# Graph sums of the first batch ahead of the up weight's turning, and the third weight's preparation spread over the first steps of the FFN

## The diff under test

All four graph sums of batch 0 are taken ahead of the up weight's turning, and its first four chunks go from VectorE to ScalarE for evacuation. VectorE adds the rows of tiles 4 to 7 only after it has rounded tile 0. Graph tiles 8 and 9 are summed in step 0 and tiles 10 to 15 in step 1 (before: 8 to 11 in step 0 and 12 to 15 in step 1). The down weight's rounding and signs start later in steps 0 and 1, and are cut finer; its turning goes from the end of step 1 to the four quarters of step 2, two chunks each, all evacuated by ScalarE (before: four by each engine). The column sums of the down weight (L885, and the two VectorE instructions on them) go from the end of step 2 and the start of step 3 into step 3. Two buffers get other places: the inner rows of tile 2 and the transposed sums of tile 0.

```diff
@@ -208,7 +208,7 @@
 
     def by_scalar(k):
 
-        return k < NW or k >= 2 * NW and k % 2 == 1
+        return k < NW + 4 or k >= 2 * NW
 
     const, gam_ld, wqk_ld, late = (sem(n) for n in ("identity_loaded", "gamma_loaded", "wqk_loaded", "hadamard_fp8_weight_loaded"))
     cset = sem("ones_set")
@@ -231,7 +231,11 @@
 
     def h0(t):
 
-        return HA if t == 0 else HB if t == 1 else H0[:, t % 2, :, :]
+        return HA if t in (0, 2) else HB if t == 1 else H0[:, t % 2, :, :]
+
+    def zt(t):
+
+        return Z0 if t == 0 else ZT
 
     def sum_bank(i):
 
@@ -239,7 +243,7 @@
 
     def turn_bank(k):
 
-        return ps[:, 4 + (k % 4 if k < 2 * NW else (k - 2 * NW) % 3), :]
+        return ps[:, 4 + k % (4 if k < 2 * NW else 2), :]
 
     def turned_ctx(eng, b):
 
@@ -265,6 +269,7 @@
     early = Arena(mem, base + 4 * I)
     H1, HA = early.take([IT, P]), early.take([IT, P])
     YC, HQ = early.take([4, 512]), early.take([4, 512])
+    Z0 = HQ[:, 0:2, :].rearrange("p n (a b) -> p n a b", a=4)
     assert early.at <= a.at
     OT = a.take([S])
     MX = a.take([2, G, TB])
@@ -543,32 +548,32 @@
             act.wait_ge(ws_ok, 2)
             ternary(1, (0, 1))
             ternary(1, (2, 3))
+            evacuate(1, range(4))
             act.wait_ge(ab, 1)
-            magnitudes(2, (0,))
             deviations(0)
-            magnitudes(2, (1, 2, 3))
+            magnitudes(2, range(4))
 
             def between(i, c):
 
                 if (i, c) == (0, 0):
                     deviations(1)
+                elif (i, c) == (0, 2):
                     act.wait_ge(ws_ok, 3)
-                elif (i, c) == (0, 1):
-                    weight_rounded(2, (0, 1))
-                elif (i, c) == (0, 2):
+                    weight_rounded(2, (0,))
+                elif (i, c) == (0, 3):
+                    weight_rounded(2, (1,))
+                elif (i, c) == (1, 0):
                     weight_rounded(2, (2, 3))
-                elif (i, c) == (0, 3):
+                elif (i, c) == (1, 1):
                     weight_signs((0, 1))
-                elif (i, c) == (1, 0):
+                elif (i, c) == (1, 2):
                     weight_signs((2, 3))
-                elif (i, c) == (1, 1):
+                elif (i, c) == (1, 3):
                     deviations(2)
-                elif i == 1:
-                    evacuate(2, (2 * c - 3,))
-                    if c == 3:
-                        evacuate(2, (5, 7))
-                elif (i, c) == (2, 1):
-                    deviations(3)
+                elif i == 2:
+                    if c == 1:
+                        deviations(3)
+                    evacuate(2, (2 * c, 2 * c + 1))
 
             def quantise(k, c):
 
@@ -604,7 +609,7 @@
                 for c in range(4):
                     if trans:
                         act.wait_ge(zt_ps, 4 * (i - 2) + c + 1)
-                        act.activation(ZT[:, c % 2, :, :], TBk.rearrange("p (a b) -> p a b", a=4), ACT.Copy).then_inc(zt_ok, 1)
+                        act.activation(zt(i - 2)[:, c % 2, :, :], TBk.rearrange("p (a b) -> p a b", a=4), ACT.Copy).then_inc(zt_ok, 1)
                     if quant and c == 0:
                         act.wait_ge(ys_ok, i - 2)
                         quantise(i - 3, 0)
@@ -630,7 +635,7 @@
                             act.wait_ge(q_ok, i - 4)
                         act.wait_ge(n_ps, i - 3)
                         act.activation(XNT, TC.rearrange("p (a b) -> p a b", a=KT), ACT.Copy).then_inc(nt_ok, 1)
-                    if i < 3:
+                    if i < 4:
                         between(i, c)
             act.wait_ge(c_ok, 1)
             steps(tile_step)
@@ -712,8 +717,8 @@
                     k, g = n * NW + at, ORDER[n][at]
                     if at % 4 == 0:
                         pe.wait_ge(tern, 4 * n + (2 + at // 2 if n < 2 else 4))
-                    if k >= 2 * NW + 3:
-                        evacuated(pe, k - 3)
+                    if k >= 2 * NW + 2:
+                        evacuated(pe, k - 2)
                     elif k >= 4:
                         evacuated(pe, k - 4)
                     o = turn_bank(k).bitcast(BF16)
@@ -770,11 +775,11 @@
             worst()
             turned(0, range(4, 8))
             total(1)
-            graph(0, (0, 1))
+            graph(0)
             turned(1, range(4))
-            graph(0, (2, 3))
+            graph(1, (0,))
             turned(1, range(4, 8))
-            graph(1)
+            graph(1, (1, 2, 3))
             pe.wait_ge(late, 32)
 
             def sums_turned(i, c):
@@ -830,11 +835,8 @@
                         low = XQ[:, k * P:(k + 1) * P].bitcast(BF16).rearrange("p (f two) -> p f two", two=2)[:, :, 0]
                         ins = pe.transpose(TC.bitcast(BF16)[:, k * P:(k + 1) * P], low, m["EYEB"])
                     ins.then_inc(xt_ps, 1)
-                if i == 0:
-                    total(2)
-                if i == 2:
-                    evacuated(pe, 2 * NW + 2)
-                    evacuated(pe, 2 * NW + 5)
+                if i == 3:
+                    evacuated(pe, 3 * NW - 1)
                 if trans:
                     sums_turned(i, 0)
                 if down:
@@ -866,24 +868,23 @@
                         elif c == 0:
                             pe.wait_ge(xup, NT)
                         for q in range(4):
-                            ins = pe.matmul(Y[:, c % 2, q * P:(q + 1) * P], ZT[:, c % 2, q, :], m["HAD"], start=True, stop=True)
+                            ins = pe.matmul(Y[:, c % 2, q * P:(q + 1) * P], zt(i - 2)[:, c % 2, q, :], m["HAD"], start=True, stop=True)
                         ins.then_inc(y_ps, 1)
                     if down and c == 2:
                         normal_turned(i - 4)
                     if i == NT + 1:
                         rows(0, 0, 0, c)
-                    if i < 2:
-                        graph(2 + i, (c,))
-                    if i == 1 and c >= 2:
-                        turned(2, ((0, 1, 2), (3, 4))[c - 2])
-                if i == 1:
-                    turned(2, (5, 6, 7))
-                if i == 2:
-                    evacuated(pe, 3 * NW - 2)
-                    evacuated(pe, 3 * NW - 1)
-                    for q in range(IT):
-                        ins = pe.matmul(Dn, ONESB, m["WDT"][:, q, :], start=q == 0, stop=q == IT - 1)
-                    ins.then_inc(cs_ps, 1)
+                    if (i, c) == (0, 1):
+                        total(2)
+                    for t in {(0, 1): (8,), (0, 3): (9,), (1, 0): (10,), (1, 1): (11,), (1, 2): (12, 13), (1, 3): (14, 15)}.get((i, c), ()):
+                        graph(t // TB, (t % TB,))
+                    if i == 2:
+                        turned(2, (2 * c, 2 * c + 1))
+                    if (i, c) == (3, 1):
+                        evacuated(pe, 3 * NW - 2)
+                        for q in range(IT):
+                            ins = pe.matmul(Dn, ONESB, m["WDT"][:, q, :], start=q == 0, stop=q == IT - 1)
+                        ins.then_inc(cs_ps, 1)
             def scores(u, g, b, n):
 
                 d, k, t, j = (g - 2) % KV // 2, g % 2, n // G, n % G
@@ -1391,40 +1392,42 @@
 
             def between(i, c):
 
-                if i == 0:
-                    if c == 0:
-                        weight_scale(2)
-                    else:
-                        add_rows((2 * TB + c - 1,))
-                    if c == 2:
-                        deviation(1)
-                elif i == 1:
-                    add_rows((2 * TB + 3 + c,))
-                    if c == 0:
-                        row_stats(2)
-                    if c == 2:
-                        deviation(2)
-                        evacuate(2, (0,))
-                    if c == 3:
-                        evacuate(2, (2,))
-                        add_rows((NT - 1,))
-                        evacuate(2, (4, 6))
-                elif c == 0:
+                if (i, c) == (0, 2):
+                    weight_scale(2)
+                    deviation(1)
+                elif (i, c) == (0, 3):
+                    add_rows((8,))
+                elif (i, c) == (1, 0):
+                    add_rows((9,))
+                elif (i, c) == (1, 1):
+                    add_rows((10,))
+                elif (i, c) == (1, 2):
+                    add_rows((11,))
+                    row_stats(2)
+                    add_rows((12,))
+                elif (i, c) == (1, 3):
+                    add_rows((13, 14, 15))
+                elif (i, c) == (2, 0):
                     row_stats(3)
-                elif c == 2:
+                elif (i, c) == (2, 1):
+                    deviation(2)
+                elif (i, c) == (2, 2):
                     deviation(3)
-                elif c == 3:
+                elif (i, c) == (2, 3):
                     settle(1, slice(TB, NT))
+                elif (i, c) == (3, 3):
+                    v.wait_ge(cs_ps, 1)
```

(11 more changed lines are left out.)

## What the kernel has to compute

```python
x = x + graph(ctx, layernorm(x))      # 4 batches x 512 rows x 512 columns
x = x + ffn(layernorm(x))             # BitNet FFN, 512 -> 2048 -> 512
x = x + attention(layernorm(x), ctx, ctx)
x = x + fp8_linear(layernorm(x))

# graph: A is masked to the top 153 values of each row of sim, per batch
A = sigmoid(sim) * (sim >= threshold)
A = (A + swapaxes(A, -1, -2)) * 0.5
graph = (1 - gamma) * layernorm(x) + gamma * A

# ffn: each weight becomes -1, 0 or 1 (times its mean magnitude)
gate = bitlinear(x, w_gate); up = bitlinear(x, w_up)
out  = h_bitlinear(silu(gate) * up, w_down)   # a Walsh-Hadamard transform first
```

## The kernel as it stood

| | |
|---|---|
| Measured time, median of 3 | 965.49 us (964.96 to 966.75) |
| Profiled execution: its own time | 964.98 us |
| Profiled execution: span | 963.2 us, 14033 instructions |
| TensorE (PE) busy | 791.9 us, 82% |
| VectorE (DVE) busy | 815.3 us, 85% |
| ScalarE (ACT) busy | 686.6 us, 71% |
| GpSimd (POOL) busy | 320.8 us, 33% |
| Mean granted TensorE clock | 0.926 of full speed |

### One profiled run, no edit

One profiled execution on the slowest core, in us unless ns is written; L12 is line 12 of the kernel. 1 busy time (PEld: TensorE's weight loads), 2 busy tenths in 40 slices (PEclk: granted clock), 3 DMA queues, 4 the chain that ended last, 5 costly groups with the idle time before them and its releaser, 6 DMA issues. The chain is left out here.

```text
span 963.2 us, 14033 instructions
## 1 busy us (share of the span) xinstructions
PE 791.9 (82%) x4693; PEld 384.9 (40%) x4731; DVE 815.3 (85%) x1257; ACT 686.6 (71%) x1153; POOL 320.8 (33%) x514
## 2 busy tenths in 40 slices
PE   7302077888999999998868999999999999988844
PEld 3102064545666666666623333322333233322222
DVE  5889996889999999999576888898888988899785
ACT  3869777546877877877637777776777777766765
POOL 6153300010543344343344333333333333333324
PEclk9756598899999999999988999999999999999969
DMA  8403140000011011012931222333333332000078
GB/s 307 184 1 103 72 175 1 1 1 1 1 33 34 1 35 34 1 34 54 121 58 34 43 43 44 43 43 42 43 43 43 43 43 43 2 2 2 2 213 137
DMA packets 49528, 51.91 MB, mean 54 GB/s; under 512 B 7600, under 2 KB 38320, under 8 KB 48944
## 3 DMA queue, kind: packets, MB, share of 16 engines
q1 hardware_dynamic: 44080, 46.42, 21.6%
q0 software_dynamic: 5376, 4.59, 3.0%
HBM read 34.34 MB, written 16.25 MB: 53 GB/s over the span
## 5 line engine op out<-in xcount | busy, mean ns | idle before, releaser
L656 ACT ACTIVATE mem<-ps 128x512 f32<-128x512 f32 x512 | 281.1, 609 | 109.8 <-PE ps L900 106.7
L1523 DVE TENSOR_REDUCE mem<-ps 128x2 f32<-128x1024 f32 x256 | 306.1, 1222 | 61.8 <-PE ps L921 56.1
L900 PE MATMUL ps<-mem 99*128 99x512 bf16 x512 | 179.4, 385 | 7.0 <-ACT mem L656 4.6
L921 PE MATMUL ps<-mem 96*128 96x512 bf16 x512 | 154.9, 384 | 15.1 <-DVE mem L1523 14.8
L941 PE MATMUL ps<-mem 128*32 128x512 f32 x1024 | 136.2, 605 | 0.2 <-issue 0.2
L900 PEld LDWEIGHTS ps<-mem 99*128 99x128 bf16 x512 | 48.8, 97 | 168.3 <-ACT mem L656 107.5
L1436 DVE TENSOR_TENSOR mem<-mem 128x1024 f32<-128x1024 f32 x64 | 77.9, 1217 | 0.4
L1437 DVE TENSOR_TENSOR mem<-mem 128x1024 f32<-128x1024 f32 x64 | 77.9, 1218 | 0.0
L869 PE MATMUL ps<-mem 128*128 128x128 f32 x512 | 72.9, 286 | 3.4 <-ACT mem L607 3.4
L1151 POOL TENSOR_TENSOR mem<-mem 128x256 f32<-128x256 f32 x32 | 25.2, 788 | 135.6 <-DVE mem L1563 135.6
L858 PE MATMUL ps<-mem 128*128 128x512 bf16 x253 | 67.0, 387 | 3.8 <-DVE mem L1501 3.5
(11 more groups left out here) (244 smaller groups left out, 1340.2 us busy)
## 6 DMA issues: line engine op xcount, KB each, us to landing
mem<-q_parts SPq DMA_DIRECT2D x96, 128.0 KB, 4.1
q_parts<-mem SPq DMA_DIRECT2D x24, 256.0 KB, 3.0
mem<-in_x SPq DMA_DIRECT2D x4, 1024.0 KB, 10.4
mem<-in_L_ffn_w_gate SPq DMA_DIRECT2D x4, 1024.0 KB, 14.5
mem<-in_L_ffn_w_up SPq DMA_DIRECT2D x4, 1024.0 KB, 6.6
mem<-in_L_ffn_w_down SPq DMA_DIRECT2D x4, 1024.0 KB, 6.7
out<-mem SPq DMA_DIRECT2D x16, 256.0 KB, 3.0
out<-mem POOLq DMA_DIRECT2D x16, 256.0 KB, 3.9
```

Of the source, the lines that this page charges most:

```text
L656: act.activation(PT[:, g % 2 * TB + n // G, n % G, :], ST[:, BANKS[n], :], ACT.Exp, scale=HD ** -0.5).then_inc(e_ok, 1)
L900: pe.matmul(ST[:, BANKS[n], :], KS[0:ROWS, d, k, t * P:(t + 1) * P], QS[0:ROWS, d, G * k + j, :], start=True, stop=True).then_inc(st_ps, 1)
L921: ins = pe.matmul(SM[half(u, c)][:, h, :], QS[0:KROWS, d, G * k + 2 * (c % 2) + h, t * P:(t + 1) * P], KS[0:KROWS, d, k, :], start=True, s ...
L1523: v.tensor_reduce(MX[:, g % 2, 2 * (c % 2):2 * (c % 2) + 2, c // 2:c // 2 + 1], SM[half(u, c)], AX.X, ALU.max, negate=True).then_inc(mx_ok, 1)
```

## Measured

About level: a run takes 0.27% more time than it did.

The changed kernel takes 967.99 us (median of 22 executions, 964.64 to 968.81) against 964.84 us (median of 22, 962.4 to 966.75) before. The ratio is 1.0027, with a 95% interval of 1.0018 to 1.0035: slower by about 3 us, where 958.0 us was forecast. The profiled execution took 965.70 us and is one of the shorter ones, so two more executions of the changed kernel were traced, of 967.87 and 966.91 us (under the experiments).

The account below looks back on a forecast made before the run. No engine was taken as full up to the FFN's first steps, VectorE as setting the pace from step 3. Gains of 1.9 + 4 + 3 - 1, less small waits, made 7.5 us: 958.0 us, range 954.0 to 962.5.

Parts of the forecast that it names:

- Tile 0 is rounded over 4 us earlier: Before step 0: VectorE loses the 2.48 us evacuation and tiles 4 to 7's rows (about 2.5 us), so rounds tile 0 earlier.
- step 0 begin only 1.9 us earlier: Start of step 0: ScalarE works at the down weight's magnitudes until about 144 us before taking out tile 0; gain 1.9 us.
- Steps 0 and 1 give about 4 and 3 us more: Step 0: fewer graph tiles and less rounding, about 4 us; step 1: two more tiles but no turning, another 3 us.
- Step 2 gives back 1 us: Step 2 takes the turning and eight evacuations of 1.02 us; VectorE is full with about 24 us; 1 us given back.
- The column sums' 1.4 us: Step 3: VectorE's levels begin near 210 us instead of 219.42; the column sums' 1.4 us come back later in the step.
- From step 3 on VectorE sets the pace: FFN from step 3 on: VectorE bounds, so bringing its levels of step 3 forward should reach the end.
- 968 us if steps 1 and 2 take 10 us more than reckoned: Steps 1 and 2: ScalarE's pieces, graph sums and VectorE's additions wait over two banks; slower by over 0.2% had chance 0.07.

Follow-up runs that it names:

- first part of the change alone: Kernel before, with only batch 0's graph sums first, four up-weight chunks evacuated by ScalarE and tiles 4 to 7 added after tile 0's rounding: 965.24 us.

## Review

### Why the prediction was wrong

The main cause of the slower time is that the new order of the lists makes TensorE wait twice where it did not wait before: 6.44 us in step 2 of the FFN for a copy by ScalarE, which stands behind a buffer that VectorE frees late, and 2.13 us at the start of step 4 for the down weight's column sums. The FFN is a pipeline of steps, and each begins here with TensorE's transposes of a tile's rows. Counted from an event ahead of the change (VectorE's first masking), step 2 begins 8.3 to 9.0 us earlier, in three traces of the changed kernel; step 5 begins 0.03 us earlier in one and 1.0 and 0.7 us later in the others. With two edits that take both waits away, and nothing else changed, the kernel took 960.03 us, against 967.99 us with them and 964.5 us for the kernel before beside it (ratio 0.9952, interval 0.9931 to 0.9973). In its trace step 5 begins 5.0 us earlier than before the change. So the two waits cost 5.0 to 6.0 us by the start of step 5, and 4.2 us more are handed back in steps 2 to 4 without them.

- **"Tile 0 is rounded over 4 us earlier, but ScalarE's magnitudes let step 0 begin only 1.9 us earlier."** The first half is right: the transposes of the rounded rows came 4.8 us earlier by the same count. The 1.9 us was mis-sized: the first gate product came 0.5 to 0.9 us earlier. The end of the down weight's magnitudes on ScalarE was taken as fixed, at 144 us. It is not: the up weight is turned later than before, so that the first load of the down weight starts 2.9 us later by the same count, and ScalarE waits about 0.47 us for each of the four pieces (the idle time ahead of L475, put down to the DMA). By the same count the magnitudes end 1.2 to 1.4 us later than before the change. With this first part of the change alone the kernel took 965.24 us, level with the 964.5 us of before.
- **"Steps 0 and 1 give about 4 and 3 us more."** Right in sum, not term by term: step 0 gave 2.6 to 3.5 us and step 1 gave 5.0 us. Together with the start of step 0 they make the 8.3 to 9.0 us at the start of step 2. That this is what 1.9 + 4 + 3 add up to is in part luck, as two terms were too large and one too small.
- **"Step 2 gives back 1 us, since VectorE is full there."** This is the step that failed. In the first trace step 2 takes 27.35 us and not 20.75, which is 6.6 us back (5.2 and 5.1 us in the two others). VectorE's work was counted rightly, at about 24 us: the durations of its instructions in step 2 add up to 23.7 us (it is busy for 21.7 us, as neighbours overlap). But work of 24 us does not fit with a step of 20.75 + 1 us, and no room was left for any wait. And one arrow was left out: ScalarE's deviations of tiles 12 to 15 share a buffer with those of tiles 8 to 11, and VectorE is done with those only after quarter 1 of step 2, at 195.91 us. Before the change it had been done a step earlier. ScalarE stands 4.96 us, and, since it works in the order of its list, the two evacuations and the copy that TensorE needs stand behind. TensorE idles 6.44 us, and its granted clock over the 6 us that follow is 0.50 (1.2 GHz) in the first trace, 0.73 and 0.74 in the two others. With that VectorE piece moved ahead of the statistics, ScalarE's wait was 1.38 us, TensorE's longest wait in the step 3.02 us, step 2 took 22.34 us, and the kernel 963.62 us, 4.4 us less than the changed one. With both edits step 2 took 23.79 us. So without the missed wait it still gives back 1.6 to 3.0 us, and not 1.
- **"The column sums' 1.4 us come back later in the step."** The two VectorE instructions are that long (0.68 and 0.69 us); what they hold up was left out, and so was TensorE's part: its sixteen products for these sums (3.6 us) now lie in step 3, which takes 19.83 us against 18.86 even with both waits gone. TensorE's first down product needs the sums, and VectorE now makes them near the end of its list of step 3: TensorE waits 2.13 us, and in three of the four traces that have this wait the clock then fell, so that the product took 5.1 to 5.3 us and not 3.6. TensorE's steps 3 and 4 together took 39.8 to 41.7 us, against 37.5 before. With VectorE's two instructions one quarter earlier the wait was gone, step 4 took 18.78 us, and the kernel 962.09 us. That is 5.9 us less than the changed kernel, of which the one trace shows 1.2 to 2.9 us in step 4; the rest is not explained.
- **"From step 3 on VectorE sets the pace."** Wrong from step 4 on, and with it the second wait looked cheap. In the kernel before, VectorE is busy for 17.68 of the 18.86 us of step 3 and TensorE for 15.49, but in step 4 TensorE is ahead, with 18.07 of 18.61 us against 17.44. From 250 to 340 us in the kernel before, TensorE is busy 89.42 of 90 us and VectorE 84.32, in this table of busy times and granted clock:

```profile
core 0: us, PE busy (x) PEld busy (x) DVE busy (x) ACT busy (x) POOL busy (x), PEclk, DMA share, GB/s
250.00:340.00 90.00, 89.42 (x610) 60.56 (x621) 84.32 (x122) 71.53 (x128) 41.06 (x41) 1.00 0.07 19
```

  TensorE's steps take 17.67 us each (one takes 17.82), so that a microsecond by which step 5 begins later is about one at the end: with both waits gone, step 5 began 5.0 us earlier than before the change and the kernel took 4.4 us less.
- **"968 us if steps 1 and 2 take 10 us more than reckoned."** The other side was named with nearly the right time (967.99), but for another place and reason, which is luck: step 1 gave more than forecast, and the loss is 5 to 7 us in step 2 and 2 to 4 us in steps 3 and 4. Its chance of 0.07 was too small for a reckoning in which each engine's list had been followed, but not each arrow between them.
- **What is left.** The two waits, with the 4.2 us beside them, bring the gain to about nothing at step 5. The trace nearest to the median (967.87 us) is 2.9 us longer than that of the kernel before: 0.2 us lie ahead of the masking, 1.0 us between it and step 5, 0.9 us between steps 5 and 15, and 0.8 us behind. The 0.9 us is there in all three traces of the changed kernel; its cause wasn't settled (last section). The last piece is within what kernels of this study differ by there (535.3 to 537.4 us).

### What to carry to other kernels

When work moves in a list that an engine takes in order, write down for each moved piece what it waits for, the freeing of its buffer included, and what stands behind it in the same list. A piece that was never waited for before becomes the last arrow of a chain when its consumer stays and its producer moves. Work out which engine is full in the stretch behind the change from its busy time there, and count what delays that engine's entry into the stretch as time at the end (here 5.0 us at step 5 and 4.4 us in the time), with what its clock may lose after a wait.

### What the runs showed of the hardware

- The same wait, 2.13 or 2.14 us of idle TensorE, was followed by a fall of the clock to 1.2 GHz in the second and third trace of one kernel and by none in the first; sixteen matmuls then took 5.30, 5.18 and 3.61 us. With no edit, step 4 is 1.7 us longer in two executions than in the third. After the wait of 6.44 us in step 2 it is the first trace that loses more: its clock stays at 1.2 GHz for the next 6 us (0.50), against a mean of 0.73 and 0.74 in the others, and its step 2 is 1.4 to 1.5 us longer. So the two nearly cancel, and steps 2 to 4 differ by 0.4 us in all. The Trainium skill ("TensorE: Matmul & The Clock Gate", section "What's actually happening") says that the clock follows how busy TensorE has lately been and that the point at which it changes varies from run to run; the three traces agree with the second, as the same wait is followed by a fall in two of them and by none in one.
- A few VectorE instructions take 0.4 us longer than their like, always the same ones. In the changed kernel's timeline of VectorE they are

```profile
256.04 0.88 DVE L1445 TENSOR_SCALAR mem<-mem 128x512 f32<-128x512 f32 x1
...
265.10 1.63 DVE L1440 TENSOR_TENSOR mem<-mem 128x1024 f32<-128x1024 f32 x1
...
389.35 1.65 DVE L1440 TENSOR_TENSOR mem<-mem 128x1024 f32<-128x1024 f32 x1
```

  where the others take 0.54 and 1.22 us. All three come in all three executions of the changed kernel, at the same places of its program; the kernel before has none of them from 150 us to the end of the FFN. TensorE's steps 6 and 14 take 18.08 and 18.11 us there and not 17.67, which is the 0.9 us between steps 5 and 15. The two go together in all eight traces of this study: the kernel with only the deviations moved has all three, the two kernels with the column sums earlier have only the last one and only a longer step 14, and the kernel before and the one with only the first part of the change have none. That the long VectorE instruction makes the long step is not shown, as TensorE's timeline marks no wait in step 6. What stretches them wasn't tried.
